# Reordering VectorE's and GpSimd's work inside the groups of a three-block transformer kernel, and TensorE's transposes of the score maxima

**Profiler page.** How to read it: one execution, slowest core, us unless ns; L and a number is a source line. 1 busy time by engine, 2 the same in 40 slices (tenths; PEclk the granted TensorE clock), 3 DMA queues, 4 the chain that set the end, 5 groups by cost and what they waited for, 6 DMA issues and landing times.

```text
span 731.8 us, 11129 instructions
## 1 busy us (share of the span) xinstructions
PE 519.6 (71%) x3506; PEld 318.4 (44%) x3506; DVE 452.8 (62%) x1421; ACT 318.7 (44%) x454; POOL 258.2 (35%) x638
## 2 busy tenths in 40 slices
PE   2594768754725737549958967976996768989766
PEld 2370321432413414226635744653674436566544
DVE  7415595768867777675567575666667675553421
ACT  0212422442623625436746826945673732524201
POOL 6100134556554555554433542452353330000000
PEclk9855575675856857767987966986898875757856
DMA  7234120610200201102000200010020020000000
GB/s 204 89 101 143 38 53 26 197 53 22 73 14 0 75 1 47 28 12 63 1 1 2 62 13 0 27 50 1 1 74 1 2 73 1 2 1 1 1 24 8
DMA packets 47451, 29.04 MB, mean 40 GB/s; under 512 B 6004, under 2 KB 45462, under 8 KB 47268
## 3 DMA queue, kind: packets, MB, share of 16 engines
q1 hardware_dynamic: 47394, 28.34, 13.5%
HBM read 22.28 MB, written 5.94 MB: 39 GB/s over the span
## 4 chain that ended last, share of the span: by engine, by line
PE 46%; DVE 26%; issue 12%; POOL 10%; ACT 4%; SPq 1%; DMA 1%; POOLq 0%; DVEq 0%; ACTq 0%
PE A L1813 10%; PE D L1833 5%; PE O L1660 3%; DVE nm L1112 3%; PE D L1621 3%; PE D L1747 3%; DVE sc L1122 2%; DVE vb L1320 2%; PE A L1818 2%; PE D L1844 2%; DVE xh L1046 2%; POOL qsc L725 2%; PE A L1646 2%; POOL qsc L720 2%; DVE Pt L1184 2%
## 5 line engine op out<-in xcount | busy, mean ns | idle before, releaser
L910 ACT ACTIVATE PT<-A 128x1024 f32<-128x1024 f32 x96 | 98.1, 1022 | 94.1 <-PE A L1646 93.8
L1813 PE MATMUL A<-h2T,W 128*128 128x256 f32 (+1 forms) x240 | 95.1, 491 | 1.6 <-ACT h2F L881 1.2
L840 ACT CAST sc<-D 128x512 bf16<-128x512 f32 x96 | 55.7, 584 | 85.4 <-PE D L1621 85.3
L1621 PE MATMUL D<-KS,QS 54*128 54x256 bf16 x384 | 45.6, 320 | 61.0 <-DVE nm L1112 56.3
L1112 DVE TENSOR_REDUCE nm<-D 128x2 bf16<-128x512 f32 x96 | 66.3, 691 | 25.6 <-PE D L1621 24.7
L718 POOL TENSOR_SCALAR qsc<-vb 64x1 f32<-64x1 f32 x64 | 19.4, 303 | 176.4 <-DVE vb L1320 176.4
L1660 PE MATMUL O<-PT,V 128*32 128x256 f32 x768 | 68.4, 479 | 7.0 <-DVE ob L1149 5.9
L690 POOL TENSOR_TENSOR rstd<-ve,mhalf 128x2 f32<-128x2 f32 x24 | 18.7, 780 | 151.2 <-DVE ve L1038 151.2
L1833 PE MATMUL D<-W,G 128*128 128x144 f32 (+1 forms) x480 | 65.9, 288 | 1.6 <-ACT G L870 1.3
L1833 PEld LDWEIGHTS D<-W,G 128*128 128x128 f32 (+1 forms) x480 | 60.9, 190 | 7.6 <-issue 4.1
L1813 PEld LDWEIGHTS A<-h2T,W 128*128 128x128 f32 (+1 forms) x240 | 44.7, 233 | 25.7 <-issue 21.5
(11 more groups left out here) (264 smaller groups left out, 1039.4 us busy)
## 6 DMA issues: line engine op xcount, KB each, us to landing
parts_scratch<-parts SPq DMA_DIRECT2D x36, 144.0 KB
QS<-parts_scratch SPq DMA_DIRECT2D x144, 36.0 KB
KS<-parts_scratch SPq DMA_DIRECT2D x144, 36.0 KB
W<-in_L_cond_w_dram SPq DMA_DIRECT2D x10, 288.0 KB
gates<-gates_scratch SPq DMA_DIRECT2D x3, 576.0 KB, 5.5
W<-in_L_cond_W_dram SPq DMA_DIRECT2D x1, 1134.0 KB
WF<-in_L_cond_w_dram SPq DMA_DIRECT2D x5, 216.0 KB
x<-in_x_dram SPq DMA_DIRECT2D x4, 144.0 KB, 2.7
```

What stands on the lines that cost most here:

```text
L840: release(nc.scalar.copy(sc[:, h // 2, :, :], D(name)[:, :].rearrange("p (n k) -> p n k", n=NT)), name)
L910: release(nc.scalar.activation(PT[:, n % NPT, :, :], A(name)[:, :, :], ACT.Exp, scale=SCALE), name)
L1621: last = mm(d[e][:, k * T:(k + 1) * T], QS[i][rows, h // 2, k * P:(k + 1) * P], KS[i][rows, h // 2, :], start=True, stop=True)
L1813: mm(o, W1[L][:, e, c * P:c * P + rows], h2T[:, :], start=True, stop=False)
```

**Starting point.**

| | us |
|---|---|
| time of the profiled execution | 733.54 |
| its span in the profile | 731.8 |
| PE busy | 519.6 (71%) |
| DVE busy | 452.8 (62%) |
| POOL busy | 258.2 (35%) |
| ACT busy | 318.7 (44%) |
| one maximum of an even head on DVE (L1112), mean | 0.691 |
| chain that ended last, by engine | PE 46%, DVE 26%, issue 12%, POOL 10%, ACT 4% |
| busy from 138 to 185 us: PE / DVE | 26.35 / 36.61 of 47 |
| busy from 335 to 395 us: PE / DVE | 46.89 / 37.40 of 60 |

**Reference program.**

```python
x = L0(x, c)    # x += gate * attention(modulate(layernorm(x))); x += gate * mlp(modulate(layernorm(x)))
x = L1(x, c)    # the same, with a mixture of 4 experts, the top 2 weighted, for the MLP
x = L2(x, c)    # the same, with a layer norm of q and k in each head
U, _ = qr(P)                    # P is 144 x 64
R = expm(A(c))                  # A skew-symmetric, 64 x 64, from silu(c) @ W.T + b
z = x @ U
x = x + ((z @ R) - z) @ U.T
```

**Patch.** DVE's and POOL's Householder step goes from the start of a group (`i == 0`) to its end, behind the layer norm's moments and deviation. On DVE the weight splits follow the step, and the first half of the odd heads follows both, at the end of group 4 instead of its start. The second half of the odd heads goes ahead of `cut_input` in group 7 instead of behind it. On POOL `third_parts` goes from group 0 to group 1. On PE the transposes of the maxima go behind the unit's last values.

```diff
-    ODD_AT = {4: (0, 4), 7: (4, 8)}
+    ODD_AT = 4
@@ gpsimd
                 for g in range(H // 2):
-                    if u < NU:
-                        for name in rotation_jobs(u, g)[0]:
-                            rotation(name)
-                    if g == 0 and u + 2 < 2 * B or g == SPREAD_AT + 1 and 2 * B <= u + 2 < NU:
+                    if g == 1 and u + 2 < 2 * B or g == SPREAD_AT + 1 and 2 * B <= u + 2 < NU:
                         third_parts(u + 2)
...
                     if u + 3 < NU and g == norm_at(u)[0]:
                         deviation(LN_ORDER.index((1, u + 3)))
+                    if (u, g) in QR_AT:
+                        rotation(("qr", QR_AT[u, g]))
@@ vector
-                    if g == H // 2 - 1 and u + 3 < NU and norm_at(u)[1] < g:
-                        cut_input(u + 3)
                     for i in range(3):
                         if u + 1 < NU:
                             for h in scores_at(u, g, i)[::2]:
                                 maxima(u + 1, h)
-                            if i == 0 and g in ODD_AT:
-                                odd_maxima(u + 1, *ODD_AT[g])
...
                         if i == 0 and u < NU:
-                            for name in rotation_jobs(u, g)[0]:
+                            for name in on_array(rotation_jobs(u, g)[0]):
...
                         if i == 1 and u >= 1:
                             for e in mlp_at(u - 1, g)[1]:
                                 mixture(u - 1, e)
+                    if u + 1 < NU and g == H // 2 - 1:
+                        odd_maxima(u + 1, HP // 2, HP)
+                    if g == H // 2 - 1 and u + 3 < NU and norm_at(u)[1] < g:
+                        cut_input(u + 3)
                     if g == SPREAD_AT and 2 * B <= u + 2 < NU:
                         second_parts(u + 2)
-                    if (u, g) in CUT_AT:
-                        cut_weights(CUT_AT[u, g])
...
                     if u + 3 < NU and g == norm_at(u)[0]:
                         norm_1(u + 3)
+                    if (u, g) in QR_AT:
+                        rotation(("qr", QR_AT[u, g]))
+                    if (u, g) in CUT_AT:
+                        cut_weights(CUT_AT[u, g])
+                    if u + 1 < NU and g == ODD_AT:
+                        odd_maxima(u + 1, 0, HP // 2)
@@ tensor
-                    if g == H // 2 - 1 and u + 1 < NU:
-                        maxima(u + 1)
                     if u + 3 < NU and g == norm_at(u)[1]:
                         input_transposed(u + 3)
                 if u < NU:
                     values(u, HG - 1)
+                if u + 1 < NU:
+                    maxima(u + 1)
```

**Outcome.** New time over old: 1.0221, so slower.

The changed kernel takes 746.09 us (median of 4 runs, 745.94 to 746.78) against 730.74 us of the kernel before on the same chip: the ratio is 1.0221, with a 95% interval of 1.0178 to 1.0263. It is slower by 15.4 us. The forecast was 719 us. The traces are of single executions, of 733.54 us before and 746.78 us after, so their spans differ by 13.3 us and not by 15.4.

A forecast was written before the change was run, and what follows sets the result against it. The prediction took DVE to set the pace in the first block and PE to be the fuller engine in the second. Its terms, 12 - 2.5 + 3.5 - 2 = 11 us gained, gave 719 us, range 704 to 731.

The forecast's parts named there:

- In the second block PE is the fuller engine and waits little, so I expect little there.: Second block: PE, not DVE, is the fuller engine, so little gain was expected from the change there.
- The group 4 stall: First block, group 4: PE idles 6.84 us for a maximum behind DVE's list; 3 us gained in each of four units.
- At a unit's end in the first block: Unit ends: maxima come no sooner, split and step precede the last division; 0.5 us lost in each of five units.
- Values ahead of the transposes: Second and third blocks: values ahead of the maxima may give 0.5 us in each of seven units, 3.5 us.
- The last step, later by part of a group: Before the reflectors: the last Householder step comes later by part of a group and may cost 2 us.
- The way in which it ends slower: Unit ends: DVE delays each projection by 1.6 us, POOL waits eat group 4's gain; about 738 us, chance 0.12.

**Why the prediction was wrong.**

The main cause: the change put the Householder step of group 6 behind the unit's last even maximum, so that two steps instead of one, each with a wait for POOL, stand between that maximum and the division of the unit's last values. In units 5 to 8, which run the experts, the projection waits for that division, and the next unit's first exponential came 10.7 to 12.4 us behind it before and after, so what the division loses the unit loses. The stretch from the end of the maximum to the division went from between 4.4 and 4.7 us to between 7.5 and 7.7 us in these units, 12.4 us in all, and the four units from 241.6 to 255.4 us; the whole span grew by 13.3 us. With that one step moved to group 0 in those four units alone they took 244.3 us and the kernel 736.46 us instead of 746.09 (ratio to the kernel before 1.0075 instead of 1.0221); with it moved in units 1 to 4 too, the four units took 241.4 us and the kernel 737.23 us.

Of the 3.2 us in unit 6, 1.62 us are the step itself (424.81 to 426.43), 1.38 us its wait for POOL and 0.79 us the wait of the step of group 7; against them, that step was 0.53 us shorter (1.09 us instead of 1.62).

Point by point:

- *"In the second block PE is the fuller engine and waits little, so I expect little there."* This is the step that failed. PE's waits there were indeed short, none for DVE over 4.1 us, but at each unit's end DVE's list, done in order, was on the path. PE's wait for the divided values went from 10.4 to 16.5 us over units 5 to 8, that for the last maxima from 7.4 to 11.1 us. With the one step moved away in these units the two together were 16.5 us. The sum had a gain of 0.5 us for each of these units, from the values ahead of the transposes, and nothing for the second step; each lost about 3.5 us.
- *The group 4 stall shrinks by 3 us in each of four units, 12 us in all.* The mechanism was right: PE's idle time at that place went from 6.84 to 2.75 us, and DVE's wait for the residual from 2.75 to 0.55 us. It did not stay. From the sixth to the seventh exponential units 1 to 4 took 8.8 to 9.4 us before and 5.3 to 5.7 us after, but from their last exponential to the next unit's first 10.5 to 11.6 us before and 13.2 to 16.2 us after. The four units together gained 2.3 us.
- *At a unit's end in the first block the step takes the place of the input split ahead of the odd heads, the split and a step then precede the last division, and about 0.5 us is lost.* The exchange was seen, its size was not. A split and a step stood ahead of that division before, too (at 173.65 and 177.13 us, the division at 179.53); new was a second step. And two steps had come to lie one maximum (0.7 us) apart, too close for POOL's chain between them: in units 3 and 4 DVE stood 2.4 us ahead of the step of group 6 and 0.75 us ahead of that of group 7. From the last maximum to the division units 1 to 4 went from 5.8 to between 7.1 and 9.5 us.
- *Values ahead of the transposes give a little.* With the transposes put back the kernel took 745.13 us, the same within the intervals; the division waits for DVE's list and not for the values.
- *The last step, later by part of a group, costs 2 us.* Units 9 to 11 with the tail took 3.8 us longer (167.0 to 170.8 us); how much of that is the last step no run shows.
- *The way in which it ends slower* (a full step of 1.6 us ahead of each projection, the gain in group 4 lost to waits for POOL: 738 us) was near the mechanism, but it counted no wait ahead of the projection, and it was given a chance of 0.12.

Moving the steps alone in the kernel before cost more than the whole change (752.72 us, ratio 1.0298), and putting them all back ahead in the changed kernel gave only a little under half back (740.13 us). The traces put the rest on what lay between them: before, the second half of the odd heads (1.8 us) stood between the steps of groups 6 and 7 and hid POOL's chain. With the steps back ahead and the odd heads behind both, the step of group 7 waits 1.38 us in units 5 to 7 and 2.4 us in units 1 to 4. No run moved the odd heads alone, so this part is read and not tested.

What stays open: about 4.7 us by which the kernel with the step moved in units 5 to 8 is still slower than the kernel before. The traces cannot place them, since the execution traced with the step moved was the fastest of its six, and its span of 732.2 us is only 0.4 us over that of the kernel before. Units 0 to 4 are 5.5 us shorter in it, and two stretches are longer. Units 5 to 8 take 2.7 us more, and PE is busy 2.6 us longer in them (196.6 instead of 194.1 us, at a mean granted clock of 0.81 instead of 0.83). Unit 9 takes 53.7 us; it grew from 49.9 to 52.3 us in the changed kernel, where its first step, 1.0 us of DVE, stands right ahead of the split of its MLP input. It was 51.9 us with the steps alone moved in the kernel before, and 48.9 us with the steps put back ahead in the changed kernel, so the place of the steps is the likely reason there. No run moved unit 9's steps by themselves.

**What to carry to other kernels.**

Work that is "off the path" on an engine that runs its list in order is on the path of whatever stands behind it in the list: before moving it to the end of a group, find what the next group's and the unit's last hand-over wait for, and count how many such pieces now lie ahead of it. A chain that goes to another engine and back takes its time between two of its steps (here 4.2 to 6.5 us from one step to the next, where the changed kernel's DVE had to wait), so two steps with less work than that between them leave a wait open; what stood between them was filling it. And a stage in which each wait is short can still lose time nearly one for one where its units join: here the four stretches ahead of a division grew by 12.4 us and the four units by 13.8.

**What the runs showed of the hardware.**

POOL's power operation of a step (L720, 64 values) took 0.55 us at the median, but 1.04 us in unit 6 of the changed kernel, where DVE's maximum of two tensors in SBUF started within 0.1 us of it (426.43 us). All 22 of the 64 calls in the changed kernel that took over 0.8 us overlapped such a maximum or a split of weights. POOL's row in the timeline:

```profile
426.48 1.04 POOL L720 TENSOR_TENSOR qsc<-qsc,phalf 64x1 f32<-64x1 f32 x1
```

It goes the other way too: DVE's update of `Pt`, with two tensors from SBUF, took 0.84 us where POOL's addition of the residual was under way (424.74 to 425.54 us) and 0.31 us one step later, beside a POOL operation on only 128x2 values (429.92 to 430.62 us). The Trainium skill, "SBUF — State Buffer", section "Who interferes with whom", says that a DVE instruction with two SBUF inputs contends with a GpSimd instruction that reads SBUF. The traces agree, with these two pairs of times. The change put the odd heads right behind a step, and L720's mean rose from 584 to 721 ns over its 64 calls; where the two meet, the chain that the next step waits for is 0.5 us longer. The meeting was not new everywhere: before, in units 5 to 7, the odd heads met the chain's second power operation (L725), which took 1.09 us in each. The mean busy time of the chain's eight operations went only from 3.04 to 3.10 us.
